# The first FFN's first half interleaved with the last four slots of the first attention stream, and the row maxima turned later in a slot

## What was changed

The first half of the first FFN's first step (gate and up products, 24 matmuls) is put between the slots 16 to 19 of a0 on TensorE, ScalarE and VectorE: `heads("a0")` stops behind slot 15 and hands its `slot` to `ffn0`. TensorE runs slot 16 behind the first pair of gate and up chunks, slot 17 behind the second, slots 18 and 19 within the product with h1. The FFN's inner values move to columns that the drain doesn't use, and its weights are split one slot earlier. In every slot of a0 and a1, `turn_maxima` moves on TensorE from the slot's start to behind the first scores and the first transposed scores; on ScalarE, in a0, the first `upper_part` moves ahead of `maxima`.

```diff
-PIECES_FROM = 7
+PIECES_FROM = 6
...
-    hA, hB, hC = carve(early, 4, TOK), carve(early, 4, TOK), carve(early, 4, TOK)
-    at_hA = place["early"] - 3 * 4 * TOK
+    hA, _, hB, _, hC = [carve(early, 4, TOK) for _ in range(5)]
+    at_hA = work0 + 2 * TOK
+    hAr = [in_early_r(at_hA + 4 * TOK, 4, TOK), in_early_r(at_hA, 4, TOK)]
+    hBr = [in_early_r(at_hA + 12 * TOK, 4, TOK), in_early_r(at_hA + 8 * TOK, 4, TOK)]
...
         # ScalarE, heads(l)
             def slot(n):
                 score, up = 0 <= n < NG, n + (3 if l == "a0" else 4)
+                if l == "a0" and 0 <= up < NG:
+                    upper_part(up, 0)
                 if 0 <= n + 1 < NG:
                     maxima(n + 1)
-                if l == "a0" and 0 <= up < NG:
-                    upper_part(up, 0)
                 if score:
                     exponentials(n, 0)
...
-            for n in range(-EARLY, NG + EARLY):
+            for n in range(-EARLY, NG + (0 if l == "a0" else EARLY)):
                 slot(n)
...
+            return slot
         # ScalarE, ffn0(slot)
                     if c:
                         gated_upper(c - 1)
+                    if i == 0 and c == 1:
+                        slot(NG)
                 gated_upper(3)
+                if i == 0:
+                    slot(NG + 1)
                 for n, h in ((1, hB), (2, hC)):
                     for c in range(4):
+                        if i == 0 and (n, c) == (1, 2):
+                            slot(NG + 2)
+                        if i == 0 and (n, c) == (2, 0):
+                            slot(NG + 3)
...
         # TensorE, heads(n, l)
             def slot(m):
                 lead, score, new = 0 <= m + 2 < NG, 0 <= m < NG, 0 <= m + 4 < NG
-                if 0 <= m + 1 < NG:
-                    turn_maxima(m + 1)
                 if lead:
                     scores(m + 2, 0)
                 if score:
                     scores_T(m, 0)
+                if 0 <= m + 1 < NG:
+                    turn_maxima(m + 1)
                 if 0 <= m - 2 < NG:
                     turn_values(m - 2)
...
         # TensorE, ffn0(slot)
-            start(pe, "f0")
+            pe.wait_ge(*at(attn, "exp_done", HU * NG))
+            pe.wait_ge(*at(attn, "max_done", HU * NG))
+            pe.wait_ge(*at(attn, "turned", 2 * NG))
             pe.wait_ge(w_loaded["f0"], NW["f0"])
-            pe.wait_ge(s["w_lower"], len(SPLIT["a0"]))
+            pe.wait_ge(s["w_lower"], 2)
...
                         split_product(bank[6 + c % 2][:, :], [w[:, c * P:(c + 1) * P] for w in w2r], xTr)\
                             .then_inc(s["v_full"], 1)
+                    if i == 0:
+                        slot(NG + pair[0] // 2)
+                if i == 0:
+                    pe.wait_ge(s["w_lower"], len(SPLIT["a0"]))
                 for n, w, h in ((1, hid1r, hAr), (2, hid2r, hBr)):
...
                         ins.then_inc(s["a_full"], 1)
+                        if i == 0 and n == 1 and c % 2:
+                            slot(NG + 2 + c // 2)
+                if i == 0:
+                    pe.wait_ge(*at(attn, "right_evac", RIGHT.index(("o", NB - 1)) + 1))
                 if nxt:
                     turn_x(*nxt)
...
         # VectorE, ffn0(slot, normed)
                     dve.scalar_tensor_tensor(out=hA[:, c, :], in0=bank[6 + c % 2][:, :], scalar=scl[:, 1, c:c + 1],
                                              in1=silu[:, c % 2, :], op0=ALU.mult, op1=ALU.mult).then_inc(s["v_evac"], 1)
+                    if i == 0 and c == 0:
+                        slot(NG)
                     if c:
                         h_lower(i, 0, c - 1)
                 h_lower(i, 0, 3)
                 if i:
                     layer_norm(s, i - 1)
+                else:
+                    slot(NG + 1)
+                    slot(NG + 2)
                 for c in range(4):
                     h_lower(i, 1, c)
+                if i == 0:
+                    slot(NG + 3)
+                    normed(NB - 1)
```

More of the change, by code:

```diff
@@ L184, in build @@
     place["early"] = work0
-    silu = carve(early, 2, TOK)
-    hA, hB, hC = carve(early, 4, TOK), carve(early, 4, TOK), carve(early, 4, TOK)
-    at_hA = place["early"] - 3 * 4 * TOK
     def in_early_r(at, a, n):
         return early_r[:, at:at + a * n].rearrange("p (a n) -> p a n", a=a)
-    hAr = [in_early_r(place["early"], 4, TOK), in_early_r(at_hA, 4, TOK)]
-    hBr = [in_early_r(place["early"] + 4 * TOK, 4, TOK), in_early_r(at_hA + 4 * TOK, 4, TOK)]
-    assert place["early"] + 8 * TOK <= 17700
+    silu = carve(early, 2, TOK)
+    hA, _, hB, _, hC = [carve(early, 4, TOK) for _ in range(5)]
+    at_hA = work0 + 2 * TOK
+    hAr = [in_early_r(at_hA + 4 * TOK, 4, TOK), in_early_r(at_hA, 4, TOK)]
+    hBr = [in_early_r(at_hA + 12 * TOK, 4, TOK), in_early_r(at_hA + 8 * TOK, 4, TOK)]
     place["early"] = work0
@@ L753, in heads @@
             s = sems[l]
-            start(act, l)
+            if l == "a0":
+                start(act, l)
             nxt = (sems[LAYERS[LAYERS.index(l) + 1]], 0)
@@ L846, in heads, with ffn0 @@
                     left("v", 0)
-        def ffn0():
+            return slot
+        def ffn0(slot):
             s = sems["f0"]
-            start(act, "f0")
             act.wait_ge(w_loaded["f0"], NW["f0"])
@@ L1137, in ffn3 @@
                 step(i, i + 1 < STEPS)
-        heads("a0")
-        ffn0()
+        ffn0(heads("a0"))
         heads("a1")
@@ L1168, in heads @@
             s = sems[l]
-            start(pe, l)
             nxt = (sems[LAYERS[LAYERS.index(l) + 1]], 0)
@@ L1324, in heads @@
             pe.wait_ge(aug_ready, (14, 21)[n])
-            for m in range(-EARLY, NG + EARLY):
+            for m in range(-EARLY, NG + (0 if n == 0 else EARLY)):
                 slot(m)
@@ L1338, in split_product, with ffn0 @@
             return ins
-        def ffn0():
-            s = sems["f0"]
-            start(pe, "f0")
+        def ffn0(slot):
+            s, attn = sems["f0"], sems["a0"]
+            pe.wait_ge(*at(attn, "exp_done", HU * NG))
+            pe.wait_ge(*at(attn, "max_done", HU * NG))
+            pe.wait_ge(*at(attn, "turned", 2 * NG))
             pe.wait_ge(w_loaded["f0"], NW["f0"])
-            pe.wait_ge(s["w_lower"], len(SPLIT["a0"]))
+            pe.wait_ge(s["w_lower"], 2)
             def step(i, more):
@@ L1820, in ffn3 @@
                 step(i, i + 1 < STEPS)
-        heads(0, "a0")
-        ffn0()
+        ffn0(heads(0, "a0"))
         heads(1, "a1")
@@ L1905, in heads @@
             s = sems[l]
-            start(dve, l)
             def turn(g, a):
@@ L2008, in heads @@
                         dve.wait_ge(loaded, 16)
-            normed(NB - 1)
+            if n:
+                normed(NB - 1)
+            return slot, normed
         def add_out(s, i, src):
@@ L2017, in add_out, with ffn0 @@
             dve.wait_ge(*W(s, "resid", i, 1, 2))
-        def ffn0():
+        def ffn0(slot, normed):
             s = sems["f0"]
-            start(dve, "f0")
             dve.wait_ge(w_loaded["f0"], NW["f0"])
@@ L2395, in ffn3 @@
                 step(i, i + 1 < STEPS)
-        heads("a0")
-        ffn0()
+        ffn0(*heads("a0"))
         heads("a1")
```

## The computation

```python
x = _layernorm(x + _L0_attn_ref(x, ...))   # "a0": 16 heads of 8
x = _layernorm(x + _L0_ffn_ref(x, ...))    # "f0"
x = _layernorm(x + _L1_attn_ref(x, ...))   # "a1": 16 heads of 8
...
def _L0_attn_ref(...):
    q = proj(Wq) * mod; k = proj(Wk) * mod; v = proj(Wv) * mod
    scores = einsum('bhid,bhjd->bhij', q, k) / sqrt(D) * cos_mat
    w = softmax(scores); w = (w + roll(w, 1)) / sqrt(2)
    return einsum('bhij,bhjd->bhid', w, v) ... @ Wo
def _L0_ffn_ref(...):
    h = silu(x @ w1.T * w1_s) * (x @ w2.T * w2_s)   # 128 -> 512, the first half
    h = gelu(h @ h1.T * h1_s)                       # 512 -> 512
    h = gelu(h @ h2.T * h2_s)
    return h @ w3.T * w3_s                          # 512 -> 128
```

## The kernel as it stood

| | before |
|---|---|
| median of 3 runs | 808.89 us |
| profiled execution, its own time | 811.62 us |
| profiled execution, span of the slowest core (core 6) | 809.8 us |
| spans of the 8 cores | 796.2 to 809.8 us |
| granted TensorE clock, mean of a core | 0.909 to 0.930 |
| TensorE matmul busy | 687.4 us (85%) |
| VectorE / ScalarE / GpSimd busy | 518.0 / 396.1 / 231.1 us |

### One profiled run, no edit

The page is one execution under the profiler, slowest core; times in us unless marked ns, Lnnn a source line. Parts: engine busy times, 40 slices in busy tenths (PEclk is TensorE's granted clock), DMA queues, the critical chain, the costliest instruction groups (busy, mean ns, idle before and its releaser), DMA issues.

```text
span 809.8 us, 10471 instructions; the slowest of 8 cores (796.2 to 809.8 us)
## 1 busy us (share of the span) xinstructions
PE 687.4 (85%) x3720; PEld 479.7 (59%) x3720; DVE 518.0 (64%) x998; ACT 396.1 (49%) x687; POOL 231.1 (29%) x186
## 2 busy tenths in 40 slices
PE   5799888997788879675999999686377799999995
PEld 3555546876555533352676667364254688887884
DVE  5777726152667740548666666888975976677664
ACT  4577864451567763444555456564251433334330
POOL 3145633001000011434565466225585100000000
PEclk9999967999779996788999999889878899999998
DMA  2220000000000025000000000570000000000000
GB/s 60 67 83 23 20 1 1 0 1 1 1 1 2 2 83 146 0 2 0 1 0 1 1 0 1 156 210 1 0 1 0 1 1 1 1 13 1 1 1 13
DMA packets 22821, 18.24 MB, mean 23 GB/s; under 512 B 3321, under 2 KB 21458, under 8 KB 22770
## 3 DMA queue, kind: packets, MB, share of 16 engines
q1 hardware_dynamic: 22770, 17.58, 7.8%
HBM read 16.92 MB, written 0.52 MB: 22 GB/s over the span
## 4 chain that ended last, share of the span: by engine, by line
PE 66%; DVE 17%; ACT 7%; issue 6%; POOL 2%; DMA 1%; SPq 0%; POOLq 0%; DVEq 0%; ACTq 0%
PE banks L1337 14%; PE banks L1195 5%; PE banks L1364 5%; PE banks L1759 5%; PE banks L1770 5%; PE banks L1597 4%; DVE xres L1891 4%; PE banks L1779 3%; PE banks L1248 3%; PE banks L1207 3%; ACT early L774 2%; PE banks L1231 2%; PE banks L1676 2%; DVE mid L2291 2%; DVE max L2289 2%
## 5 line engine op out<-in xcount | busy, mean ns | idle before, releaser
L1337 PE MATMUL banks<-xTr,early_r 128*128 128x512 f32 (+1 forms) x368 | 108.7, 415 | 6.8 <-DVE early L2205 6.8
L1939 DVE TENSOR_REDUCE neg_max<-banks 128x2 f32<-128x512 f32 x128 | 82.4, 687 | 41.6 <-PE banks L1207 41.5
L689 POOL TENSOR_TENSOR early<-early 128x512 f32<-128x512 f32 (+1 forms) x48 | 71.4, 1511 | 55.1 <-DVE early L2205 30.8
L1337 PEld LDWEIGHTS banks<-xTr,early_r 128*128 128x128 f32 (+1 forms) x368 | 68.9, 191 | 29.5 <-DVE early L2205 7.2
L600 POOL TENSOR_TENSOR rstd<-mv,epsc 128x4 f32<-128x4 f32 x12 | 2.4, 201 | 290.3 <-DVE mv L1886 290.3
L774 ACT ACTIVATE early<-banks 128x512 f32<-128x512 f32 x128 | 68.8, 589 | 12.8 <-PE banks L1231 12.6
L2212 DVE TENSOR_TENSOR early_r<-early,wg_upper 128x512 fp32r<-128x512 f32 (+2 forms) x52 | 43.9, 851 | 35.5 <-ACT wg_upper L1007 35.5
L1195 PE MATMUL banks<-xT,aug 128*128 128x256 f32 x192 | 59.0, 438 | 3.9 <-ACT xT L739 1.8
L1102 ACT ACTIVATE mid<-banks,early 128x512 f32<-128x512 f32 x32 | 22.1, 689 | 74.7 <-PE banks L1337 71.0
L1891 DVE TENSOR_SCALAR xres<-r,mv,rstd 128x128 f32<-128x128 f32 x48 | 45.3, 1036 | 11.6 <-POOL rstd L602 11.6
L1337 PE MATMUL banks<-xTr,w_upper 128*128 128x512 f32 x128 | 43.8, 426 | 7.1 <-DVE mid L2344 6.4
(11 more groups left out here) (267 smaller groups left out, 1548.0 us busy)
## 6 DMA issues: line engine op xcount, KB each, us to landing
early<-in_L_ffn_h_wT SPq DMA_DIRECT2D x8, 256.0 KB, 2.8
early<-in_L_ffn_W SPq DMA_DIRECT2D x2, 1024.0 KB
early<-in_L_ffn_Wg SPq DMA_DIRECT2D x2, 1024.0 KB
early<-in_L_ffn_Wl SPq DMA_DIRECT2D x2, 1024.0 KB
mid<-in_L_ffn_Wg SPq DMA_DIRECT2D x1, 1408.0 KB, 9.0
mid<-in_L_ffn_Wu SPq DMA_DIRECT2D x1, 1408.0 KB, 13.1
mid<-in_L_ffn_Wd SPq DMA_DIRECT2D x2, 512.0 KB, 13.8
early<-in_L_ffn_W SPq DMA_DIRECT2D x2, 512.0 KB
```

The source lines that it names most:

```text
L689: pool.tensor_tensor(h, h, share2[0:n, j % 2, :], op=ALU.mult).then_inc(s["scaled"], 1)
L1337: ins = pe.matmul(to, w[a], x[:, b, :], start=(k == 0), stop=(k == 2))
L1939: dve.tensor_reduce(neg_max[:, g % 2, :, hh], bank[2 + hh % 2].rearrange("p (q n) -> p q n", q=2), AX.X, ALU.max, negate=True).then_inc(s[ ...
```

## A guess before measuring

TensorE was taken to set the pace without being full, waiting in a0 and the drain and alternating with ScalarE in a1. Gains of 4.5 + 1 + 3.5 + 2.5 = 11.5 us gave 797.4 us; predicted 797.5, 8 in 10 between 788 and 806.

## Measured

Change in run time: -1.6%.

The changed kernel takes 800.10 us (median of 5 runs, 796.36 to 842.25) against 808.89 us before (5 runs beside it, 805.82 to 812.57). The ratio is 0.9843, 95% interval 0.98 to 0.9885, so the change makes the kernel 1.2 to 2.0% faster. (The ratio leaves out executions in which one die ran at a lower clock; the median doesn't, so it lies a little high.) The profiled execution after took 800.1 us, its slowest core (core 5) spans 798.3 us.

The account below looks back on a forecast made before the run.

Parts of the forecast that it names:

- the steps for a0: Two terms for a0: 4.5 us from scores put ahead of the maxima, 1 us from an earlier split in slot 12.
- 4.5 us from the later maxima in a0: a0's steady slots: first scores ahead of the maxima fill TensorE's 0.52 us wait in about 9 slots, about 4.5 us.
- 1 us from an earlier split in slot 12: a0, slot 12: upper part ahead of the maxima lets GpSimd's split, starting at 101.65, start perhaps 1 us earlier.
- 3.5 us from interleaving the drain with the first FFN: Gate and up products fill the drain's waits, about 2.3 us, and the full clock comes sooner; net about 3.5 us.
- 2.5 us from a1: a1: 0.66 us of scores beside the value copy; then ScalarE binds, 0.2 us kept for each of 13 slots.
- the drain's term: Drain of a0 interleaved with the first FFN's gate and up products: net gain about 3.5 us.
- this 0.52 us is filled: a0's steady slots: TensorE's wait for ScalarE's copy out of bank 4, 0.38 us and 0.14 us of issue, is filled.
- about 1 us for the last transpose and projection: Cost set against the interleave's gain: they move into the product with h1, about 1 us there.
- The way to a slower kernel: Maxima copied about 1 us later, row transfer behind next transposed scores; 30 slots lose 0.5 us each, about 818 us; slower 0.07.

## Looking back

### Why the prediction came out near, with the steps for a0 wrong and the drain mis-sized

The prediction was 797.5 us in a range of 788 to 806, by a sum of four terms: 4.5 us from the later maxima in a0, 1 us from an earlier split in slot 12, 3.5 us from interleaving the drain with the first FFN, 2.5 us from a1. The kernel took 800.1 us against 808.9, at a ratio of 0.9843. The direction and the range held. That the sum was near is luck in part: the terms for a0 failed, the drain's term was too small, and in a1 two errors made up for each other. The stages that the change acts on gained 9.0 us; the rest, whose code is the same, differs by as much between the cores of one kernel.

- **The main cause of the gain is the interleave.** With the interleave alone and the maxima turned early as before, the ratio was 0.9833. The stretch from a0's first residual to the first FFN's w3 product fell from 83.5 to 77.0 us (medians of the eight cores), as with the whole change (77.1). On core 0 the drain had taken 7.2 us, in which TensorE worked 3.1; in the changed kernel its instructions cost TensorE 2.1 us among the products, and there is no wait between them.
- **Wrong: "with the first scores put ahead, whose inputs are ready by then, this 0.52 us is filled".** In a0 the inputs of those scores aren't ready. They come from GpSimd's split (1.27 + 1.24 us), which before the change ended only 0.2 us ahead of the scores (65.30 and 65.53 us in one slot of core 5, and the same distance in most slots of all cores). TensorE now waits up to 0.7 us a slot for it, and since the maxima's copy stands ahead of the exponentials on ScalarE, and the exponentials ahead of the upper part that the split needs, the move lengthened a round through GpSimd, TensorE and ScalarE: the slot went from 5.65 to 5.76 us. With half of the split on VectorE the slot fell to 5.35 us with the maxima late and stayed at 5.66 with the maxima early. So 0.3 of the 0.52 us a slot was there to be had once the split was shorter, but this kernel doesn't take it.
- **Wrong, for the same reason: the split of slot 12 that holds the next scores would start 1 us earlier.** On the slowest cores it stands 74.4 us behind the first transposed scores before and 74.9 after (101.65 - 27.3 and 103.17 - 28.3); in the median of the eight cores it came 0.4 us later. The first upper part is earlier, but the split waits for both, and the second is still behind the exponentials.
- **Mis-sized: the drain's 3.5 us.** The interleave alone gave 6.5 us. The forecast counted waits of 2.3 us on the one core whose chain it read, where TensorE ran the drain at 1.2 GHz (busy 5.07 of 7.36 us); on core 0, at 2.4 GHz in the drain, the waits are 4.1 of 7.2 us. And it charged about 1 us for the last transpose and projection within the product with h1, which cost 0.22 + 0.45 us. That the full clock would come sooner was right, and more: the 24 gate and up products took 7.2 us before, at a mean clock of 0.72 to 0.79 on the eight cores, and 5.8 us after, at 1.00 on all of them.
- **The place of the drain's last links, which the forecast had only as a cost, decides.** With slots 18 and 19 (the last transpose and projection) put ahead of the product with h1 instead of within it, the time from the first gate product to the product with w3 went from 31.5 to 38.1 us, and the interleave gained nothing (85.4 us from a0's first residual, against 83.5 before; 1.6 us of it lie ahead of the first gate product, at a lower clock). On one core TensorE then waited from 128.5 to 134.6 us, but for a transpose and a projection, behind VectorE's gated values.
- **a1's 2.5 us held by luck: a larger gain of the slots, and a loss behind them.** The forecast had ScalarE's own work bind next and kept 0.2 us a slot. The slot fell from 4.78 to 4.26 us, 0.5 us, and it is TensorE's own chain that binds: it goes through a whole slot in 4.17 us without another engine. The stage fell by only 2.8 us, as the stretch behind the first eleven slots, 15.2 to 16.9 us before, took 15.8 us on the core whose clock was 1.00 there and 20.4 on one at 0.65, with the same matmuls. Why the clock fell lower there than before on most cores stays open; no run isolated it. With the later maxima alone the stage fell by 4.5 us and the ratio was 0.9942, its interval reaching to 0.9986.
- **The way to a slower kernel didn't come about.** The later row transfer was never what TensorE waited for in the chains read here.

### What to carry to other kernels

A wait that is filled is worth only the distance to the next condition: before moving an instruction past a wait, look up when the inputs of what moves up are made, and whether the moved instruction ends in a round that runs through the other engines' order. The drain of this pipeline cost its latency (7.2 us) and not its work (3.1 us of TensorE); put each link of a drain into a stretch of the next stage in which the engine has long independent work, and not behind a short chain of that stage. A wait read at a low clock can be too small, here 2.3 us at 1.2 GHz against 4.1 at 2.4: read it on a core at the full clock as well.

### What the runs showed of the hardware

VectorE's half of the split, two operands from SBUF, took 0.68 us at its shortest, 1.23 in the median and 1.47 at its longest (the 12 that were moved to it in a0, core 7, maxima late), against the 0.69 us expected. The timeline of this kernel, core 7, shows what a long one stands beside:

```profile
69.49 1.27 POOL L616 TENSOR_TENSOR q_p<-early 128x512 fp32r<-128x512 f32 x1 [4.50 <-ACT early L765]
70.05 1.26 DVE L1941 TENSOR_TENSOR k_p<-early 128x512 fp32r<-128x512 f32 x1
70.71 1.73 POOL L624 TENSOR_TENSOR early_r<-early,wg_upper 128x512 fp32r<-128x512 f32 x1
```

VectorE's instruction begins while GpSimd's runs and ends 0.55 us behind it, and GpSimd's next one takes 1.73 us instead of the 1.27 us it takes elsewhere. The Trainium skill, "SBUF — State Buffer", section "SBUF: two separate sides", says that VectorE with two SBUF inputs and a GpSimd instruction that reads SBUF take turns on a shared pair of ports, each blocked for the other's whole instruction. The trace agrees roughly: 0.71 us of VectorE's 1.26 lie beside GpSimd's instruction (70.05 to 70.76), and the 0.55 us behind it are near the 0.68 us that it takes at its shortest, if 0.13 below it.

The clock differed between cores that ran the same program: in the drain before, core 0 ran at 1.00 while TensorE was busy 3.11 of 7.20 us, and only the products behind it fell to 0.76, while the slowest core had 0.50 (1.2 GHz) in the drain already. At a1's end of the changed kernel, one stretch with the same matmuls took 15.8 us at 1.00, 17.8 at 0.86, 18.2 at 0.81 and 20.4 at 0.65. Stages of unchanged code differed by 9 us between the cores of one kernel (501.2 to 510.2 us), as much as the change gave.
